# One attention stage re-tiled: units of 256 queries, three row-score banks, pieces of one head in triples

## The diff under test

Units have 256 queries in place of 512, so an item has 4 units and 20 rounds in place of 12; the exponentials go in instructions of up to 128x1024. Row scores go in pieces of one head, three pieces (three banks) at a time, in 4 of 5 rounds; on the diagonal one `tensor_tensor_reduce` adds the mask and takes the maximum of the whole piece. The mask of the second scores is written ahead of the scores and spans up to 256 columns. The values of a round follow 3 rounds later; GpSimd adds the exponentials of two rounds, and TensorE sums the pair. The maximum is split on GpSimd. Sums go to DRAM, come back as 128x32, are inverted there, and are spread by DMA over the partitions; GpSimd multiplies. Items but the last are handled so; the last one is inverted on VectorE as 128x256 per unit.

```diff
--- before.py
+++ after.py
...
+    W = 256
+    KEYS = 512
+    UPI = SEQ // W
+    UNITS = UPI * ITEMS
     SLOTS = 3
-    PER_ITEM = 12
+    PER_ITEM = sum(2 * j + 2 for j in range(UPI))
     ROUNDS = ITEMS * PER_ITEM
-    PIECES = 2 * PER_ITEM
-    LEAD = 9
-    UNITS = 2 * ITEMS
-    PT = 3
+    PIECES = GH * (4 + 2 * 4)
+    TRIPLES = ITEMS * PIECES // 3
+    LEAD = 10
+    LAG = 3
+    BANKS = 3
+    SPREAD = SEQ // HD
+    PT = 6
+    UNIT_ENDS = [GH * 2, GH * 4, GH * 8, GH * 12]
...
+        junk = sb("junk", [P, 4, KEYS], BF16)
+        most = [sb(f"most{j}", [P, 2, GH, 1 + j // 2]) for j in range(UPI)]
+        nmax = sb("nmax", [P, 2, 2, GH])
+        rest = sb("rest", [P, 2, GH])
+        nparts = sb("nparts", [P, 2, P], BF16)
+        nmax_t = sb("nmax_t", [P, 2, W], BF16)
+        p = sb("p", [P, PT, GH, W])
+        pair = sb("pair", [P, 2, GH, W])
+        both = sb("both", [P, 2, 2, SEQ])
+        compact = sb("compact", [P, 2, SPREAD])
+        recip = sb("recip", [P, 2, SEQ])
+        s_ps = ps("s_ps", [P, GH, KEYS])
+        row_ps = ps("row_ps", [P, BANKS, KEYS])
+        o_ps = ps("o_ps", [P, 2, W])
...
+        def triple_of(r):
+            x = r + LEAD
+            t = -(-x * 4 // 5)
+            return t if 0 <= t < TRIPLES and t * 5 // 4 == x else None
...
+        def done_step(u):
+            n, j = divmod(u, UPI)
+            return (n * (PIECES // 3) + (UNIT_ENDS[j] - 1) // 3) * 5 // 4 - LEAD
+        turn_at = {done_step(u) + 2: u for u in range(UNITS)}
+        split_at = {done_step(u) + 1: u for u in range(UNITS)}
...
+            def sums_round_trip(n):
+                sp.wait_ge(o_taken, (n + 1) * UPI)
+                for h in range(GH):
+                    sp.dma_start(sums_d[n, h:h + 1, :], both[h * HD:h * HD + 1, n % 2, 1, :]).then_inc(sums_out, 16)
+                sp.wait_ge(sums_out, (n + 1) * GH * 16)
+                sp.dma_start(compact[:, 0, :], sums_d[n].rearrange("h (a c) -> (h a) c", c=SPREAD)) \
+                    .then_inc(sums_back, 16)
+                sp.wait_ge(recip_made, n + 1)
+                sp.dma_start(recip_d[n].rearrange("h (a c) -> (h a) c", c=SPREAD), compact[:, 1, :]) \
+                    .then_inc(recip_out, 16)
+                sp.wait_ge(recip_out, (n + 1) * 16)
+                wait(sp, o_ready, n * UPI)
+                for h in range(GH):
+                    sp.dma_start(recip[h * HD:(h + 1) * HD, 0, :], recip_d[n, h:h + 1, :].broadcast_to([HD, SEQ])) \
+                        .then_inc(recip_in, 16)
...
+            def split(u):
+                m = nmax[:, u % 2]
+                def third(e):
+                    return nparts[:].rearrange("p t (h e) -> p t h e", e=HD)[:, :, :, e]
+                pool.wait_ge(max_ready, u + 1)
+                wait(pool, rows_ready, turn_place[u - 1] + 1 if u else 0)
+                nc.gpsimd.tensor_copy(third(0), m).then_inc(split_steps, 1)
+                pool.wait_ge(split_steps, 3 * u + 1)
+                nc.gpsimd.tensor_tensor(rest[:], m, third(0), ALU.subtract).then_inc(split_steps, 1)
+                pool.wait_ge(split_steps, 3 * u + 2)
+                nc.gpsimd.tensor_copy(third(1), rest[:]).then_inc(split_steps, 1)
+                pool.wait_ge(split_steps, 3 * u + 3)
+                nc.gpsimd.tensor_tensor(third(2), rest[:], third(1), ALU.subtract).then_inc(parts_ready, 1)
...
+            def add_pair(r):
+                x0 = first_column(r)
+                pool.wait_ge(exp_ready, r + 1)
+                wait(pool, pv_ready, r - 3)
+                nc.gpsimd.tensor_tensor(pair[:, r // 2 % 2, :, x0:], p[:, (r - 1) % PT, :, x0:], p[:, r % PT, :, x0:],
+                                        ALU.add).then_inc(paired, 1)
...
+                o = both[:, n % 2, 0, cols]
+                nc.gpsimd.tensor_tensor(o, o, recip[:, n // (ITEMS - 1), cols], ALU.mult).then_inc(o_ready, 1)
...
             def row_scores(t):
-                n, i, half, pair = piece(t)
-                s = n % SLOTS
-                width, diagonal = columns_of(i, half)
-                width += P * diagonal
+                n, i, half, h, width = piece(t)
+                s, rows = n % SLOTS, slice(h * HD, (h + 1) * HD)
                 if t % PIECES == 0:
                     pe.wait_ge(qkv_in[s], (n // SLOTS + 1) * 48)
-                wait(pe, rows_taken, t)
-                for e in range(2):
-                    h = 2 * pair + e
-                    rows = slice(h * HD, (h + 1) * HD)
-                    last = nc.tensor.matmul(row_ps[:, e, 0:width], q[rows, s, i * P:(i + 1) * P],
-                                            k[rows, s, half * WIDE:half * WIDE + width], start=True, stop=True)
+                wait(pe, rows_taken, place[t] - BANKS + 1)
+                nc.tensor.matmul(row_ps[:, place[t] % BANKS, 0:width], q[rows, s, i * P:(i + 1) * P],
+                                 k[rows, s, half * KEYS:half * KEYS + width], start=True, stop=True) \
+                    .then_inc(rows_ready, 1)
+            def turn_max(u):
+                pe.wait_ge(parts_ready, u + 1)
+                wait(pe, rows_taken, turn_place[u] - BANKS + 1)
+                for i in range(2):
+                    last = nc.tensor.transpose(
+                        row_ps[:, turn_place[u] % BANKS, i * P // 2:(i + 1) * P // 2].bitcast(BF16),
+                        nparts[:, i, :], ident[:])
                 last.then_inc(rows_ready, 1)
 
...
             def scores(r):
-                n, block, c = chunk(r)
+                n, j, c = chunk(r)
                 s, x0 = n % SLOTS, first_column(r)
                 if c == 0:
-                    pe.wait_ge(nmax_ready, 2 * n + block + 1)
+                    pe.wait_ge(nmax_ready, n * UPI + j + 1)
                 wait(pe, exp_ready, r)
+                if on_diagonal(r):
+                    for h in range(GH):
+                        nc.tensor.matmul(s_ps[:, h, x0:W], ident[:], mask_t[:, 0:W - x0], start=True, stop=False)
                 for h in range(GH):
                     rows = slice(h * HD, (h + 1) * HD)
-                    nc.tensor.matmul(s_ps[:, h, x0:WIDE], k[rows, s, c * P:(c + 1) * P],
-                                     q[rows, s, block * WIDE + x0:(block + 1) * WIDE], start=True, stop=False)
+                    nc.tensor.matmul(s_ps[:, h, x0:W], k[rows, s, c * P:(c + 1) * P],
+                                     q[rows, s, j * W + x0:(j + 1) * W], start=not on_diagonal(r), stop=False)
                 for h in range(GH):
                     rows = slice(h * HD, (h + 1) * HD)
-                    last = nc.tensor.matmul(s_ps[:, h, x0:WIDE], ones_b[rows, :], nmax_t[rows, block, x0:WIDE],
+                    last = nc.tensor.matmul(s_ps[:, h, x0:W], ones_b[rows, :], nmax_t[rows, j % 2, x0:W],
...
                                             start=False, stop=True)
-                if on_diagonal(r):
-                    for h in range(GH):
-                        last = nc.tensor.matmul(s_ps[:, h, x0:x0 + P], ident[:], mask_t[:],
-                                                start=False, stop=True, skip_group_check=True)
                 last.then_inc(s_ready, 1)
 
             def values(r):
...
+                    last = nc.tensor.matmul(o_ps[rows, 0, x0:W], v[:, s, c, rows], p[:, r % PT, h, x0:W],
+                                            start=(c == 0), stop=False, skip_group_check=True)
+                if c % 2:
+                    pe.wait_ge(paired, r // 2 + 1)
+                    final = c == 2 * j + 1
+                    for h in range(GH):
+                        rows = slice(h * HD, (h + 1) * HD)
+                        last = nc.tensor.matmul(o_ps[rows, 1, x0:W], ones[:], pair[:, r // 2 % 2, h, x0:W],
+                                                start=False, stop=final, skip_group_check=True)
+                    if x0:
+                        for h in range(GH):
+                            rows = slice(h * HD, (h + 1) * HD)
+                            last = nc.tensor.matmul(o_ps[rows, 1, 0:x0], ones[:], p[:, (r - 1) % PT, h, 0:x0],
+                                                    start=False, stop=final, skip_group_check=True)
                 last.then_inc(pv_ready, 1)
 
-            for r in range(-LEAD, ROUNDS + 1):
-                todo = pieces_of(r)
+            for r in range(-LEAD, ROUNDS + LAG):
                 if 0 <= r < ROUNDS:
                     scores(r)
...
+                t = triple_of(r)
+                if t is not None:
+                    for e in range(3):
+                        row_scores(3 * t + e)
+                if r in turn_at:
+                    turn_max(turn_at[r])
+                if r >= LAG:
+                    values(r - LAG)
...
-                wait(act, pv_ready, r - PT + 1)
-                nc.scalar.activation(p[:, r % PT, :, x0:WIDE], s_ps[:, :, x0:WIDE], ACT.Exp).then_inc(exp_ready, 1)
+                wait(act, pv_ready, r - PT + 2)
```

(173 more changed lines are left out.)

114 lines of the change are left out of this document (33 added, 81 removed).

## The computation

```python
def attention(qkv_in, qkv_w, pos):
    ...
    scores = jnp.einsum('bqhd,bkhd->bhqk', q, k) / np.sqrt(HD).astype(np.float32)
    mask = jnp.tril(jnp.ones((l, l), dtype=bool))
    scores = jnp.where(mask, scores, jnp.float32(-1e+30))
    p = jax.nn.softmax(scores, axis=-1)
    o = jnp.einsum('bhqk,bkhd->bqhd', p, v)
    return o.reshape(b, l, H)
```

## The kernel as it stood

| what | value |
| --- | --- |
| time, median of 3 | 3299.1 us |
| profiled execution: its time, its span | 3305.84 us, 3304.2 us |
| whole span, busy: TensorE, VectorE, ScalarE, GpSimd | 2569.1, 1815.5, 1066.8, 761.2 us |
| attention stage: first instruction, first and last exponential | about 820, 881.3, 1396.6 us |
| attention, 820 to 1400: row scores, TensorE busy over all widths | 205.4 us |
| attention: sums on TensorE, 128x512 blocks | 53.2 us, 48 rounds |
| attention: VectorE reciprocals 128x128 | 64 of 947 ns |
| another stage: GpSimd addition of 128x1536 f32 | 4359 ns |

### Its profile

How to read it: one execution, slowest core, us unless ns; L and a number is a source line. 1 busy time by engine, 2 the same in 40 slices (tenths; PEclk the granted TensorE clock), 3 DMA queues, 4 the chain that set the end, 5 groups by cost and what they waited for, 6 DMA issues and landing times. The chain is left out here.

```text
span 3304.2 us, 34614 instructions
## 1 busy us (share of the span) xinstructions
PE 2569.1 (78%) x12160; PEld 1380.6 (42%) x12160; DVE 1815.5 (55%) x2654; ACT 1066.8 (32%) x1716; POOL 761.2 (23%) x414
## 2 busy tenths in 40 slices
PE   6999968887688888856775899999999107777676
PEld 4666545554233333224554444444444003333332
DVE  2555433433465666558785003544454745888896
ACT  2222134343032323326555002333333322333332
POOL 7566000001000000034552001221122432332330
PEclk9999979999588988967776999999999558888888
DMA  4433232221100100033432502122211375222211
GB/s 178 153 127 127 77 133 84 86 83 55 48 26 30 44 28 11 10 125 129 139 133 79 217 0 76 51 89 76 76 64 50 114 209 122 78 68 76 78 62 77
DMA packets 98730, 288.37 MB, mean 87 GB/s; under 512 B 11317, under 2 KB 44085, under 8 KB 75718
## 3 DMA queue, kind: packets, MB, share of 16 engines
q1 hardware_dynamic: 88598, 257.69, 21.5%
q0 software_dynamic: 10032, 29.36, 4.3%
HBM read 215.60 MB, written 92.41 MB: 93 GB/s over the span
## 5 line engine op out<-in xcount | busy, mean ns | idle before, releaser
L2235 DVE TENSOR_TENSOR e_mt<-e_up_ps,e_silu 128x512 f32<-128x512 f32 x64 | 44.3, 692 | 419.7 <-PE e_up_ps L2142 365.4
L1387 ACT ACTIVATE c_p<-c_s_ps 128x2048 f32<-128x2048 f32 (+1 forms) x96 | 139.2, 1450 | 420.2 <-PE c_s_ps L1344 292.7
L2155 PE MATMUL e_out_ps<-e_wo,e_mt 128*128 128x512 f32 x512 | 263.2, 596 | 0.0
L1315 PE MATMUL c_row_ps<-c_k,c_q 32*128 32x512 f32 (+3 forms) x768 | 205.5, 616 | 62.9 <-DVE c_most L1416 25.8
L2134 PE MATMUL e_gate_ps<-e_y,e_wg 128*128 (+1 forms) x512 | 235.1, 602 | 21.4 <-DMA e_wu<-in_mlp_up 21.2
L2487 PE MATMUL f_down_ps<-f_wd,f_qit 128*128 128x512 bf16 x512 | 145.4, 451 | 121.3 <-ACT f_qit L2529 81.6
L1416 DVE TENSOR_REDUCE c_most<-c_row_ps 128x2 f32<-128x1024 f32 (+3 forms) x160 | 144.9, 905 | 170.4 <-PE c_row_ps L1315 169.0
L2142 PE MATMUL e_up_ps<-e_y,e_wu 128*128 (+1 forms) x512 | 230.2, 592 | 0.0
L1638 POOL TENSOR_TENSOR e_drive<-e_od,e_coef 128x1536 f32<-128x1536 f32 x16 | 69.7, 4359 | 686.4 <-DVE e_coef L1619 686.4
L376 PE MATMUL a_fw<-a_xt,a_dft 128*128 128x256 f32 x768 | 171.8, 385 | 13.3 <-ACT a_sq L447 12.6
L2189 ACT ACTIVATE e_silu<-e_gate_ps 128x512 f32<-128x512 f32 x64 | 38.2, 597 | 436.5 <-PE e_gate_ps L2134 436.5
(11 more groups left out here) (252 smaller groups left out, 5170.8 us busy)
## 6 DMA issues: line engine op xcount, KB each, us to landing
a_xf<-in_x_twice SPq DMA_DIRECT2D x16, 1024.0 KB, 6.2
a_xl<-in_x_twice SPq DMA_DIRECT2D x16, 1024.0 KB, 8.0
h<-a_xn SPq DMA_DIRECT2D x16, 1024.0 KB, 10.5
b_x<-h SPq DMA_DIRECT2D x16, 1024.0 KB, 6.7
d_hs<-h SPq DMA_DIRECT2D x16, 1024.0 KB, 6.6
hs<-d_hs SPq DMA_DIRECT2D x16, 1024.0 KB, 7.2
e_hs<-hs SPq DMA_DIRECT2D x16, 1024.0 KB, 4.8
e_res<-h SPq DMA_DIRECT2D x16, 1024.0 KB, 4.8
```

What stands on the lines that cost most here:

```text
L1315: last = nc.tensor.matmul(row_ps[:, e, 0:width], q[rows, s, i * P:(i + 1) * P], k[rows, s, half * WIDE:half * WIDE + width], start=True, s ...
L1387: nc.scalar.activation(p[:, r % PT, :, x0:WIDE], s_ps[:, :, x0:WIDE], ACT.Exp).then_inc(exp_ready, 1)
L2155: nc.tensor.matmul(out_ps[r][:], lhs, wo[:, m, 0:H], start=(m == 0), stop=(m == MC - 1))
```

## On the chip

Run time went down by 4.5%.

The changed kernel took 3149.46 us (median of 4 runs, 3143.11 to 3152.06) against 3297.98 us before (4 runs): ratio 0.9545, 95% interval 0.9522 to 0.9569, so 4.3 to 4.8% faster. The forecast was 3245 us, at best 3195 us. The medians differ by 148.5 us. In the profiled executions the span fell from 3304.2 to 3141.5 us, that is by 162.7 us: the one before was among its longest runs and the one after the shortest, so some 14 us of the difference between these two profiles are spread from run to run.

What follows compares the result with a forecast made beforehand. The prediction took TensorE to bound the attention stage. From 3299 us it took 45 us net saved there and 20 us before the first exponential, giving 3234, then added some 10 us for new waits: 3245 us, range 3195 to 3305.

Steps and rivals of the forecast that it cites:

- TensorE's idle time ... should recover about 40 us: Attention stage: three banks, a round between triples and the shifted turn recover about 40 of 70.5 us TensorE idle time.
- The waits of 46.3 and 43.5 us: TensorE's weight loads before the change: 46.3 us waiting for VectorE to empty row banks, 43.5 us for the split maximum.
- Net about 30 us added: TensorE in attention: narrower blocks add 41 us, maximum and wider mask 15 more, pair sums take back about 25.
- 35 us from three heads side by side: Row scores on TensorE, 205 us busy before: three heads instead of two at once save 35 us.
- Two score blocks of 256 columns: Scores on TensorE: two blocks of 256 columns priced at 2.53 us, against 2.11 for one of 512.
- 25 us were to come from sums of pairs: Sums on TensorE: summing pairs takes back about 25 of the 53.2 us for sums.
- Another 20 us less: Before the first exponential, 61 us: 24 pipelined one-head pieces replace 18 two-head pieces, saving another 20 us.
- Some 10 us for new waits, GpSimd's additions among them: Added at the end of the sum: some 10 us for new waits, including those for GpSimd's additions.
- The forecast's way to a slower kernel: Small matmul starts limit TensorE, 56 us paid in full, GpSimd waits replace VectorE's: about 3320 us; chance of slower 0.14.

## Afterwards

### Why the prediction was wrong

The forecast was 3245 us (3195 to 3305), and the changed kernel took 3149 us. The main cause of the measured outcome: TensorE bound the attention stage before and after, with nearly the same work, but it no longer stood idle in it, and so was no longer put to half clock behind each idle time. From the first to the last exponential the stage took 515.3 us before and 391.3 us after, 124.0 us less. The idle time fell by 54.0 us (70.5 to 16.5). The busy time fell by 70.0 us (444.8 to 374.8), most of it clock: before, TensorE was busy at half clock for 119.6 us, after for 0.2 us. At 0.45 us for each us (what the changed kernel lost when its turn of the maximum came earlier: 35.7 us more for the same matmuls, with 78.8 us busy at half clock) that is some 54 us. About 12 us went with the waits at the row banks: with useless matmuls in the gaps at the turn the old tiling's own matmuls took 398.7 us at a clock of 0.98, and with VectorE's maxima cut short as well, so that the banks came free sooner, 379.5 us at 1.00; some 7 of these 19.2 us are clock. The last 5 us are the shape of the work (379.5 against 374.8). These parts are estimates, good to a few us.

That the gaps cause the half clock was shown from both sides. With the kernel before left as it was, and only two useless matmuls put into each of the 16 gaps at the turn, the clock rose from 0.87 to 0.98 and the kernel took 3276.4 us, 28 us less, with more work. With the changed kernel's turn moved back by two rounds (its split by one, with four buffers for the turned maximum instead of two) the clock fell from 1.00 to 0.91 and it took 3230.4 us in one run, 81 us more. In one turn before, the trace shows TensorE busy 0.96 us of three, 2.82 of the next three, then 1.58 of three at a row bank, all at a clock of 1.00 or 0.99; then come over 6 us at 0.50. This is the 1.2 GHz level of the two (1.2 and 2.4 GHz). The Trainium skill, TensorE: Matmul & The Clock Gate, section Part 1: The HAM clock gate, says that the default state is the throttled one and that activity releases it; the trace agrees, for after the change TensorE was busy 20.3 of the first 30.4 us of the stage, at 0.50, and 374.8 of the next 391.3 us, at 1.00.

Point by point:

- "TensorE's idle time ... should recover about 40 us" of 70.5: right in kind, and too small. It was 54.0 us. A round between the last maximum and the turn, and the third bank, took away all but 16.5 us: with the turn back in its gap 46.8 us of idle time came back, with two banks 62.7 us. The waits of 46.3 and 43.5 us that the forecast took for its source were those of the weight loads, 89.8 us in 70.5 us of idle time; the matmuls themselves waited 30.5 us for the row banks and 37.2 us for the split maximum.
- The step that failed: idle time was counted only once, and the granted clock of 0.87, which the profile had beside it, entered no term of the sum. It was worth some 54 us, more than any term that was there, and the largest part of the 96 us that the forecast was off.
- "Net about 30 us added" by narrower blocks, and 35 us from three heads side by side: together 5 us saved. Measured: some 5 us of work saved (379.5 against 374.8). That the sum held was luck, for its parts were read wrongly. Two score blocks of 256 columns cost 1.43 us, not 2.53, for a block of 256 columns was read at 1.26 us where a two-head piece of row scores lay on two of its four row groups (the 32 rows of one head each) and split it into two halves (it took 1.26 us at a clock of 1.00 in the old tiling too); in the new one the four heads go together, in 0.71 us. Three heads at once were priced too low: with the third piece of each triple on the rows of the second, a triple of 512 columns took 1.88 us instead of 1.04, and the kernel 46 to 52 us more.
- Of the net, 25 us were to come from sums of pairs. With sums in every round in the changed kernel the stretch took 15 us more, some 4 of them clock at its start, and the kernel 7 to 11 us more, which is not clear of the spread of the runs: under half of it.
- "Another 20 us less" before the first exponential: 30.6 us (59.5 to 28.9). Of these some 10 us are waits for VectorE: with its maxima cut to 64 columns the old tiling came there in 49.6 us.
- "Some 10 us for new waits, GpSimd's additions among them": TensorE waited for none of these additions between the exponentials, though 48 of 2355 ns and 31 of 1271 ns ran there. The forecast's way to a slower kernel, TensorE limited by starting its many small matmuls, did not come about: it took the busy time of the small blocks for their price.

The idle time, 54.0 us, the busy time, 70.0 us, and the start, 30.6 us, are 154.6 us of the 162.7 us between the two profiled spans. Of the clock's part most belongs to the gaps at the turn: with these alone filled, 17.1 us were left at half clock in place of 132.7, though the waits at the row banks stayed. The banks can do it too: one gap of 1.42 us before a bank had 6.8 us at half clock behind it in that run, and with two row banks in the changed kernel gaps of at most 0.8 us went with a clock of 0.78. Why many gaps in the one run left the clock up, and shorter ones in the other did not, stays open.

### What to carry to other kernels

Where TensorE bounds a stage and its granted clock is below 1.00 there, price a gap twice: once for its length, and once for the stretch at half clock behind it (here 0.45 us for each us that TensorE was busy at half clock), and look for the gap in windows of a few us. Before a wider or narrower tiling is costed from group rows, ask at which clock those instructions ran, and what ran between them, since a group's busy time holds both; a block in order of time, in a full-clock stretch and with nothing between, shows the price of the work. A result that comes back through two other engines wants a round of independent work between its last input and its use, and pieces of one head want as many free banks as are to run side by side: with two banks for three the kernel took 3426 us.

### What the runs showed of the hardware that was not expected

- Work that nobody uses made the kernel faster: 32 matmuls of 128x128 by 512 columns more, and 28 us less.
- The clock fell with short gaps as well: with none over 0.8 us, but 79 us of them in 656 us and the third head of each triple alone, it was 0.78. With gaps up to 1.42 us, 52 us of them in 481 us, it was 0.98 in the old tiling with its turns filled.
- `tensor_tensor_reduce` over a row bank and a mask in SBUF, 128x512, took 687 ns and another 83 ns for reading the accumulator, where the plain maximum over the same columns took 684 ns: the mask was added almost for nothing.
- Three f32 matmuls of 32 rows by 512 columns in three row groups took 1.04 us; a piece of two heads took 1.13 us at full clock in the old tiling, so the third head came for nothing.
